# First attention of a six-layer decoder: PSUM banks of the scores released one by one

**Profiler page.** One profiled execution on the slowest core, in us unless ns is written; L12 is line 12 of the kernel. 1 busy time (PEld: TensorE's weight loads), 2 busy tenths in 40 slices (PEclk: granted clock), 3 DMA queues, 4 the chain that ended last, 5 costly groups with the idle time before them and its releaser, 6 DMA issues.

```text
span 2382.5 us, 71084 instructions
## 1 busy us (share of the span) xinstructions
PE 1972.9 (83%) x28784; PEld 1422.8 (60%) x28784; DVE 1353.4 (57%) x3242; ACT 1023.4 (43%) x2024; POOL 609.1 (26%) x818
## 2 busy tenths in 40 slices
PE   6993178698889889889889898888888869899874
PEld 3321145476777667677677676677766753666542
DVE  6655754455666655656756655655665622255467
ACT  2552022444554544554545544554454422133344
POOL 5102000232233233233233232233323310033023
PEclk8996589698999989999999998998988969999887
DMA  2002011000000000000000000000000000000000
GB/s 56 1 1 73 0 33 47 1 1 2 20 3 4 20 2 7 20 1 6 20 7 0 20 7 2 21 2 9 21 1 9 1 12 27 1 1 0 1 0 18
DMA packets 50809, 28.23 MB, mean 12 GB/s; under 512 B 27998, under 2 KB 50126, under 8 KB 50702
## 3 DMA queue, kind: packets, MB, share of 16 engines
q1 hardware_dynamic: 50702, 26.60, 4.2%
HBM read 25.55 MB, written 1.05 MB: 11 GB/s over the span
## 4 chain that ended last, share of the span: by engine, by line
PE 56%; DVE 19%; issue 14%; ACT 9%; POOL 1%; DMA 0%; DVEq 0%; ACTq 0%; POOLq 0%; PEld 0%; SPq 0%; PEldq 0%
DVE arena L1574 8%; PE psum L1136 5%; PE psum L1115 4%; PE psum L1056 3%; PE psum L1073 3%; PE psum L1288 2%; PE psum L738 2%; PE psum L1305 2%; PE psum L268 2%; PE psum L1104 2%; ACT L1318 2%; PE psum L1265 2%; PE psum L1254 2%; PE psum L1098 2%; PE psum L1281 2%
## 5 line engine op out<-in xcount | busy, mean ns | idle before, releaser
L1574 DVE SCALAR_TENSOR_TENSOR arena<-arena 128x256 f32<-128x256 f32 x672 | 330.1, 539 | 5.7
L1493 POOL TENSOR_TENSOR arena<-arena,quadrant 128x1024 f32<-128x1024 f32 x33 | 66.0, 2000 | 602.5 <-DVE arena L1594 602.5
L1115 PE MATMUL psum<-arena 128*128 128x128 f32 x1024 | 153.4, 295 | 16.6 <-ACT arena L1388 16.6
L1344 ACT ACTIVATE arena<-psum 128x256 f32<-128x256 f32 x224 | 88.7, 396 | 174.4 <-PE psum L1056 102.7
L1086 PEld LDWEIGHTS psum<-arena 32*32 32x32 f32 x8448 | 85.4, 106 | 123.6 <-issue 123.6
L1086 PE MATMUL psum<-arena 32*32 32x16 f32 x8448 | 96.5, 181 | 63.2 <-DVE arena L1594 60.6
L1115 PEld LDWEIGHTS psum<-arena 128*128 128x128 f32 x1024 | 130.8, 200 | 22.7 <-ACT arena L1388 19.5
L1652 DVE TENSOR_TENSOR res<-res,psum 128x512 f32 (+1 forms) x34 | 23.4, 689 | 196.3 <-PE psum L1136 196.3
L1435 ACT ACTIVATE arena<-psum 128x384 f32<-128x384 f32 x99 | 48.7, 492 | 196.7 <-PE psum L1281 115.1
L1136 PE MATMUL psum<-g_wo,arena 128*128 128x256 f32 x408 | 119.5, 435 | 1.1 <-ACT arena L1397 1.1
L1073 PE MATMUL psum<-g_wg,arena 128*128 128x384 f32 x256 | 119.7, 599 | 0.0
(11 more groups left out here) (348 smaller groups left out, 4691.3 us busy)
## 6 DMA issues: line engine op xcount, KB each, us to landing
g_wv<-in_g_wv SPq DMA_DIRECT2D x8, 384.0 KB, 3.6
g_wg<-in_g_wg SPq DMA_DIRECT2D x8, 384.0 KB, 4.1
g_wo<-in_g_wo SPq DMA_DIRECT2D x8, 384.0 KB, 3.2
arena<-in_f_w SPq DMA_DIRECT2D x3, 704.0 KB
m_wi<-in_m_wi SPq DMA_DIRECT2D x16, 128.0 KB, 2.2
g_wk<-in_g_wk SPq DMA_DIRECT2D x16, 96.0 KB, 2.3
g_wq<-in_g_wq SPq DMA_DIRECT2D x16, 96.0 KB, 2.5
m_stage<-in_m_wgT SPq DMA_DIRECT2D x8, 176.0 KB
```

Source lines behind the costliest of these rows:

```text
L1115: ins = pe.matmul(bank[dst + st][:, h * P:(h + 1) * P], src[:, h // 2, st * P:(st + 1) * P], kM[:, h, st * P:(st + 1) * P], start=True, st ...
L1344: act.activation(x[:, m, PAD:], p, ACT.Copy)
L1574: ins = dve.scalar_tensor_tensor(y[:, m, :], x[:, m, tap:tap + S], cwb[:, m0 + m, tap:tap + 1], y[:, m, :], ALU.mult, ALU.add)
```

**Old kernel.**

| | us |
|---|---|
| median of 3 runs | 2363.49 |
| lowest and highest | 2336.64, 2379.58 |
| profiled execution, own time | 2384.23 |
| its span | 2382.5 |
| TensorE matmuls busy in the span | 1972.9 (83%) |
| VectorE busy | 1353.4 (57%) |
| ScalarE busy | 1023.4 (43%) |
| granted TensorE clock, mean | 0.899 of full speed |

**Computes.**

```python
def _L0_attn_ref(x, Wq, Wk, Wv, memory, memory_norm, memory_weight):
    q, k, v = x @ Wq.T, x @ Wk.T, x @ Wv.T          # x: (4, 256, 256)
    qh = q.reshape(b, s, 4, 8, 8)
    kh, vh = k.reshape(b, s, 8, 8), v.reshape(b, s, 8, 8)
    scores = jnp.einsum('bsqhd,bthd->bqhst', qh, kh) * (1 / sqrt(8))
    probs = jax.nn.softmax(scores, axis=-1)
    a_dot = jnp.einsum('bqhst,bthd->bsqhd', probs, vh)
    ...
    return a_dot * (1 - sigmoid(memory_weight)) + a_mem * sigmoid(memory_weight)
x = _layernorm(x + _L0_attn_ref(x, ...))
...   # five more layers
```

**Change tried.** Each bank is handed over and back by itself. The semaphores `a0_scores`, `a0_max`, `a0_scoresT` and `a0_probs` count banks instead of pairs; TensorE waits before each of the two matmuls for the bank that this one writes; the reduce over 1024 columns becomes two of 512, and so does the exponent. The order of the work on each engine stays.

```diff
--- before.py
+++ after.py
@@ -215,9 +215,6 @@
 
             return bank[2 * (m % 3) + e]
 
-        def scores_pair(m):
-
-            return psum[:, 1024 * (m % 3):1024 * (m % 3 + 1)].rearrange("p (e n) -> p e n", e=2)
 
         def attn0_sync(sp):
             sp.wait_ge(a0_mem_cleared, 1)
@@ -254,9 +251,14 @@
                 for e in range(2):
                     r = 2 * rp + e
                     rows = slice(r * RT, (r + 1) * RT)
-                    ins = pe.matmul(a0_bank(m, e)[:, :], a0_qx[x][rows, c, b * S + st * P:b * S + (st + 1) * P],
-                                    a0_km[rows, x::2, b * S:(b + 1) * S], start=True, stop=True)
-                ins.then_inc(a0_scores, 1)
+                    if m == n and n >= 3:
+                        pe.wait_ge(a0_max, 2 * (n - 3) + e + 1)
+                    elif n == LEAD:
+                        pe.wait_ge(a0_max, 2 * (LEAD - 2) + e + 1)
+                    elif m > n:
+                        pe.wait_ge(a0_probs, 2 * (n - LEAD - 1) + e + 1)
+                    pe.matmul(a0_bank(m, e)[:, :], a0_qx[x][rows, c, b * S + st * P:b * S + (st + 1) * P],
+                              a0_km[rows, x::2, b * S:(b + 1) * S], start=True, stop=True).then_inc(a0_scores, 1)
 
             def scores_T(i, m):
 
@@ -265,15 +267,18 @@
                 for e in range(2):
                     r = 2 * rp + e
                     rows = slice(r * RT, (r + 1) * RT)
-                    ins = pe.matmul(a0_bank(m, e)[:, :], a0_km[rows, x + 2 * jj, b * S + tt * P:b * S + (tt + 1) * P],
-                                    a0_qp[x][rows, :, :].rearrange("p c n -> p (c n)"), start=True, stop=True)
-                ins.then_inc(a0_scoresT, 1)
+                    pe.wait_ge(a0_max, 2 * min(i - 2 + LEAD, STEPS0 - 1) + e + 1)
+                    if i >= 3:
+                        pe.wait_ge(a0_probs, 2 * (i - 3) + e + 1)
+                    pe.matmul(a0_bank(m, e)[:, :], a0_km[rows, x + 2 * jj, b * S + tt * P:b * S + (tt + 1) * P],
+                              a0_qp[x][rows, :, :].rearrange("p c n -> p (c n)"), start=True, stop=True)\
+                        .then_inc(a0_scoresT, 1)
 
             def values(p):
 
                 u, b, x = p // 4, p // 8, (p // 4) % 2
                 jj, tt = (p // 2) % 2, p % 2
-                pe.wait_ge(a0_probs, 2 * p + 2)
+                pe.wait_ge(a0_probs, 4 * p + 4)
                 for r in range(4):
                     h = x + 2 * jj + 4 * (r % 2)
                     ins = pe.matmul(bank[6][r * VW:(r + 1) * VW, :], a0_vx[:, b * ST + tt, h, :],
@@ -282,7 +287,7 @@
 
             def max_T(u):
 
-                pe.wait_ge(a0_max, STEPS_U * (u + 1))
+                pe.wait_ge(a0_max, 2 * STEPS_U * (u + 1))
                 for c in range(DC):
                     for st in range(ST):
                         ins = pe.transpose(bank[7][:, (c * ST + st) * P:(c * ST + st + 1) * P],
@@ -315,25 +320,16 @@
             for n in range(LEAD):
                 if n < 3:
                     pe.wait_ge(a0_stored, (3, 4, 6)[n])
-                else:
-                    pe.wait_ge(a0_max, n - 2)
                 scores(n, n)
                 if n == STEPS_U + 1:
                     max_T(0)
             memory(0)
             for i in range(STEPS0 + 5):
                 if i < STEPS0:
-                    pe.wait_ge(a0_max, min(i - 2 + LEAD, STEPS0 - 1) + 1)
-                    if i >= 3:
-                        pe.wait_ge(a0_probs, i - 2)
                     if i % STEPS_U == 0:
                         pe.wait_ge(a0_qp_ready, i // STEPS_U + 1)
                     scores_T(i, LEAD + 2 * i)
                 if i + LEAD < STEPS0:
-                    if i >= 1:
-                        pe.wait_ge(a0_probs, i)
-                    else:
-                        pe.wait_ge(a0_max, LEAD - 1)
                     scores(i + LEAD, LEAD + 2 * i + 1)
                 if i < 3:
                     memory(i + 1)
@@ -400,11 +396,12 @@
             memory(0)
             for i in range(STEPS0):
                 p, m = i // 2, LEAD + 2 * i
-                act.wait_ge(a0_scoresT, i + 1)
                 if i % 2 == 0 and p >= 3:
                     act.wait_ge(a0_out, p - 2)
-                act.activation(a0_pT[p % 3][:, 2 * (i % 2):2 * (i % 2) + 2, :],
-                               scores_pair(m), ACT.Exp).then_inc(a0_probs, 1)
+                for e in range(2):
+                    act.wait_ge(a0_scoresT, 2 * i + e + 1)
+                    act.activation(a0_pT[p % 3][:, 2 * (i % 2) + e, :], a0_bank(m, e)[:, :], ACT.Exp)\
+                        .then_inc(a0_probs, 1)
                 if i < 3:
                     memory(i + 1)
                 if i >= 10 and i % STEPS_U == 2:
@@ -471,7 +468,7 @@
 
                 dve.wait_ge(a0_maxT, u + 1)
                 if u >= 2:
-                    dve.wait_ge(a0_scoresT, STEPS_U * (u - 1))
+                    dve.wait_ge(a0_scoresT, 2 * STEPS_U * (u - 1))
                 b, x = u // 2, u % 2
                 dve.tensor_tensor(a0_qp[x][:, :, :], bank[7][:, :].rearrange("p (c n) -> p c n", c=DC),
                                   a0_qx[x][:, :, b * S:(b + 1) * S], ALU.add).then_inc(a0_qp_ready, 1)
@@ -490,14 +487,16 @@
             for n in range(STEPS0):
                 x, c, sth, rp = (n // STEPS_U) % 2, (n // 4) % 2, (n // 2) % 2, 1 - n % 2
                 first = 2 * RT * rp + DH * (1 - x)
-                dve.wait_ge(a0_scores, n + 1)
                 if n == 0:
                     dve.wait_ge(a0_cleared, 1)
                 if n % STEPS_U == 0 and n >= 2 * STEPS_U:
                     dve.wait_ge(a0_maxT, n // STEPS_U - 1)
-                dve.tensor_reduce(a0_m[x][:, sth, c, first:first + 49:16],
-                                  scores_pair(n if n < LEAD else 2 * n - LEAD + 1).rearrange("p e (j n) -> p (e j) n", j=2), AX.X, ALU.max,
-                                  negate=True).then_inc(a0_max, 1)
+                m = n if n < LEAD else 2 * n - LEAD + 1
+                for e in range(2):
+                    dve.wait_ge(a0_scores, 2 * n + e + 1)
+                    dve.tensor_reduce(a0_m[x][:, sth, c, first + 32 * e:first + 32 * e + 17:16],
+                                      a0_bank(m, e).rearrange("p (j n) -> p j n", j=2), AX.X, ALU.max,
+                                      negate=True).then_inc(a0_max, 1)
                 if n % STEPS_U == 1 and n > STEPS_U:
                     queries(n // STEPS_U - 1)
                 if n == 20:
```

**Predicted.** It took a chain of scores, exponent and value matmuls to bound each attention turn, and row maxima the head; 3.4 us saved in turns less 0.7 at the head gave 2.7 less: 2361 us, 2336 to 2385.

**After the run.** Run time went up by 9.1%.

The changed kernel takes 2570.23 us (median of 4 runs, 2567.43 to 2578.41) against 2366.78 before (2336.64 to 2379.58): ratio 1.0912, 95% interval 1.0804 to 1.1019. The profiled execution took 2578.41 us, 194 more than the 2384.23 of before. Medians here are over all runs of a kernel, while ratios and their intervals leave out slow runs, those more than 1.5% above the fastest of the same kernel, so that a ratio is not the quotient of the two medians.

A forecast was written before the change was run, and what follows sets the result against it.

The forecast's parts named there:

- Nothing behind the attention sees the change except through its start: Whole kernel: the change acts only on the first attention, about 160 of 2382 us, so its reach is small.
- The first exponent starts earlier and saves 0.14 us per turn: First attention's steady part: exponent starts once its own bank is written; about 0.14 us saved per turn, 3.4 over 24 turns.
- Two halves of a maximum cost 0.07 more, 0.7 at the head: First attention's head, bound by ten row maxima: two halves at 0.60 replace one at 1.13, adding 0.7 us in all.
- The way to the other side that was named: First attention's turns: separately released scores run one after another, 1.06 us more in each of 24, 25 us, giving 2389.

**Why the prediction was wrong.**

The forecast was 2361 us, within 2% of before; the measured median is 2570.23, a ratio of 1.0912. The main cause: the change adds 61 instructions to TensorE's stream ahead of the fourth layer's loop of 1615 instructions (the trace has 1616 records of TensorE in a turn), and in its new place that loop's code is fetched again in every turn: nine packets of 16 KB a turn and 51.3 us where a turn without a fetch takes 43.8. The loop accounts for 187 of the 194 us between the two profiled executions. With 61 idle instructions (semaphore increments that nobody waits for) put ahead of it and no other change, the kernel before took 2584.71 us with 308 packets; the changed kernel with 100 more idle instructions took 2340.53 us with 30 packets. With 64 idle instructions each on VectorE and ScalarE, and none on TensorE, the kernel before took 2355.31 us.

**"Nothing behind the attention sees the change except through its start": this step failed.** It took the reach of a change to be the part of the time in which its lines run. Through the number of its instructions the change also set the place of all code behind it. The page before held signs of it: 92 code packets in a kernel whose loops could have kept theirs, and idle time put down to "issue" in front of the loop's first matmuls (21.8 us). In its trace, turns of 43.8 and of up to 51.9 us stood side by side for the same work, 24 of the first kind and 7 of the second, which suggested that the loop's code was near an edge already. At a good place both kernels fetch 30 packets; this makes the kernel before, with 161 idle instructions in front, faster (median 2341.78 us against 2371.64; ratio 0.9926, 0.9887 to 0.9966) though TensorE begins 16.8 us later, and its spread falls from 2341.78 to 2401.84 us to 2331.11 to 2352.88.

**How the fetches cost time.** In a turn of 50.9 us TensorE was idle 2.4 us longer than in one of 43.9 and its matmuls took 4.6 us longer. Over the whole loop they were busy 1365.6 us instead of 1253.3, 112 of the 187 us, while the mean granted clock was 0.87 instead of 0.94. At the head of the turn the branch back to the loop's start took 3.4 us instead of 0.2, a code packet was under way in it, and TensorE's matmuls paused for 2.72 us; then the granted clock is 0.57 of full speed over 7 us, a mixture of 1.2 and 2.4 GHz, and matmuls of 379 ns take 634. So more than half of the loss shows up as slower matmuls and not as idle time. The kernel before with 61 idle instructions has nearly the same median, 631 ns. The order is the same in every turn: the clock dropped to 1.2 GHz 2.7 to 5.6 us after the branch in all 31 turns of the changed kernel and in the 7 turns with eight fetches of the kernel before, and in none of its other 24 turns within 12 us. That the gap lowers the clock is read from this order; it was not tried apart from the fetches.

The Trainium skill, "Runtime: NRT & Kernel Launch", section "Instruction fetch mechanics", says that code comes in blocks of 16 KiB or 256 instructions and that TensorE's instruction memory holds 2048 instructions. The trace agrees on the size of a block (16,384 bytes a packet). An estimate from these figures of the Trainium skill: the memory holds eight blocks, and a loop of 1615 instructions is 6.3 blocks long, so by its place it touches seven or eight of them; with one more that is fetched ahead these are eight, which fit, or nine, which do not. Nine fetches a turn fit this, and so does that the changed kernel's loop took 1598.9 us when moved by 256 instructions, 1599.7 unmoved and 1359 when moved by 100. The single fetch in the last microsecond of a turn with eight more in the next looks like a ninth block that drives out the first. That order of events was seen, the replacement itself was not. With 16 idle instructions ahead, where by the count of the built stream the loop touches eight blocks, only nine of 31 turns were of the long kind and the kernel before took 2400.24 us (one run); this stays open.

The same section of the Trainium skill says that a taken branch has to wait for a fetch when its target lies outside the current window of two pages. The trace agrees on the wait, 3.3 to 3.9 us for the branch where code was fetched, and not on the window: at a good place the branch back over the whole loop ran with no fetch in any of 31 turns and took 0.2 us, and the measurement decides. It also calls the cost of crossing a block mostly hidden; in this loop nine fetches cost 7 to 8 us a turn, and here too the measurement decides.

**"The first exponent starts earlier and saves 0.14 us per turn": wrong, by a small sum.** The forecast let the exponent of one bank start while the other bank was still being written. Four steps took 8.61 us before (99.78 to 108.39) and 8.68 after (100.23 to 108.91), 0.04 more per turn of two steps. Rows of the timeline after:

```profile
104.57 0.70 PE L273 MATMUL psum<-arena 32*128 32x512 f32 x2
...
105.10 0.59 PE L273 MATMUL psum<-arena 32*128 32x512 f32 x2
...
105.73 2.06 ACT L403 ACTIVATE arena<-psum 128x512 f32<-128x512 f32 x4 [1.54 <-PE psum L273]
...
106.38 1.61 PE L260 MATMUL psum<-arena 32*128 32x512 f32 x4
```

Each score matmul is two passes. The first passes begin 0.11 us apart, but the second passes of both banks begin together at 105.10 and take 0.59, so both banks are ready at the same moment: the exponent starts 1.16 us behind the scores, 1.17 before. The 0.11 was there at the start of a matmul and not at its end. What is left is the price of two exponents of 512 columns, 1.09 us for a pair instead of 1.02. The first plain score does start earlier, 1.81 us into the turn instead of 2.25, but the value matmuls wait for the second.

**"Two halves of a maximum cost 0.07 more, 0.7 at the head": right for the maxima, but the head lost more than them.** Rows of the timeline after:

```profile
40.71 10.84 DVE L497 TENSOR_REDUCE arena<-psum 128x2 f32<-128x512 f32 x18
...
53.17 3.31 DVE L497 TENSOR_REDUCE arena<-psum 128x2 f32<-128x512 f32 x5 [1.03 <-PE psum L260]
```

Eighteen half maxima took 10.84 us, 0.60 each, as estimated, and the first twenty ended 12.0 us after the first began, where ten whole ones took 11.40. But the first transposed scores came 15.0 us behind the first maximum instead of 13.2, 1.8 more. The other 1.2 us lie between those maxima and the scores, a stretch that the sum left out; in it VectorE waited 1.03 us for plain scores, and before the change it did not. Why is open. With 0.04 in each of some 24 turns the attention became 2.8 us longer where 2.7 less had been forecast; beside the loop's 187 us either is small.

**The way to the other side that was named** (scores that no longer run side by side, 25 us) did not happen: where transposed and plain scores ran side by side before, they still start within 0.01 us of each other (100.23 and 100.24 us).

**What to carry to other kernels.**

A change in a straight part of a kernel moves the code of every loop behind it. Before forecasting a small effect, look at the code packets of the whole run and at "issue" idle time at the head of the large loops: if a loop's turns come in two lengths for the same work, its place may be at an edge, and some tens of instructions added ahead of it can cost or give back far more than the change is about (61 cost 9% here, 100 more gave it back, 16 did little). To judge the change itself, time it with the loops at the same place, by idle instructions at the head of the stream, and read the changed stage from its own rows.

**What the runs showed of the hardware.**

- A TensorE loop of 1615 instructions ran with no code fetch at all in any of 31 turns (30 packets in the whole run) or with nine in every turn (308), depending on its place: nine with 61 instructions more ahead of it than in the kernel before, none with 161, nine again with 317.
- At other places turns of either kind came mixed: the kernel before as it was (92 packets), with idle instructions on VectorE and ScalarE alone (56), and moved by 16 (110). The kernel's spread of 60 us over 19 runs shrank to 22 us over 10 at a place without fetches.
- The branch that closes this loop took 0.2 us where no code was fetched and 3.3 to 3.9 us where it was.
- A semaphore increment alone took 151 ns on TensorE, from one to the next, when many stood in a row; the trace records 51 ns as the duration of one.
- The loop's closing branch is instruction 4089 of the built stream before the change. Where exactly between 16 and 61 instructions on every turn begins to fetch, and why not as soon as that branch is past instruction 4096, stays open.
